# A fused FFN and selective-scan kernel: the scanned states get a third buffer, B's rows lose their fourth, and W_x is loaded in permuted order

## The chip, the cores and the metric

The kernel runs on one core of a Trainium2 chip. The metric is device time in microseconds from one launch, taken as the median of several executions. Beside it stands one profiled execution, whose trace gives the rows below.

## The reference

The kernel computes, for 8 sequences of 1024 tokens with 512 features, `x + ssm(layernorm(x)) + ffn(layernorm(x))`. The FFN part works with weights and activations rounded to a 4-bit grid; the change does not touch it. The part that matters here is the selective scan (D_INNER is 1024 channels, D_STATE is 16 states):

```python
xz = x @ W_in                                    # x_branch, z
xc = silu(causal_conv4(x_branch) + conv_b)
ssm = xc @ W_x                                   # 16 columns B, 16 columns C, 1 column dt
dt = softplus(ssm[..., -1:] + dt_bias);  A = -exp(A_log)
h[t] = h[t-1] * exp(dt * A) + (dt * xc) * B      # per channel and state
y[t] = sum over states of h[t] * C
out  = ((y + xc * D_param) * silu(z)) @ W_out
```

## The kernel before

The program has three phases, one after the other. `phase_w` prepares the FFN weights and some first results (xc, B, C and dt of the very first chunk); `phase_a` does the layer norm and the FFN; `phase_b`, from about 1796 us of the span to its end, does the selective scan. Only `phase_b` changes.

`phase_b` goes over 16 chunks of 512 tokens. Chunks 0, 2, 4 and so on are the first halves of a sequence, chunks 1, 3, 5 and so on the second halves, whose scans start from a carried state. A hardware loop holds two chunks in its body and runs over chunks 2 to 13; the others are written out around it. Each chunk has 32 slots, k = 0 to 31: 2 groups of 4 x 128 channels by 16 states. In one slot, with channels on the partitions and the 512 tokens along the row:

- POOL (`drive`, L1176) makes v = u * B in two instructions of 128x1024, into one of two buffers v; B's row of this state comes by DMA, spread over all partitions, into one of four buffers `b_rep` (`load_b`, L1073).
- ACT (`part`, L1366) makes four tiles decay = exp(dt * A) in PSUM, in three rotating banks.
- DVE (`scan`, L1411) runs four scans of 128x512 into `hs`, one of two buffers by k modulo two. The buffer is free when the transposes (`turned`) and the weighing (`weighed`) of slot k-2 are done, and when, in a first half, ACT has copied its last column (`carried`).
- PE (`turn_states`, L1545) transposes quarters of `hs` into PSUM, and DVE (`add_state`, L1425) multiplies each by C and adds it to `acc`. For 28 of the 32 states the last quarter goes another way: POOL (`weigh`, L1186) multiplies it by C's row into `hw`, and PE (`turn_weighed`, L1555) transposes and sums it.

The order of the work on each engine is written out by hand in tables (`ACT_AT`, `POOL_AT`, `SP_AT`, `MM`). POOL's order in slot k is: `drive(k)`, then `weigh(k-2)`, then extras of that slot, namely a sum and a product for dt and u ("sp", L1205, and "du", L1211) in slots 7, 11, 29 and 31, and one product "y2" (L1201) in slots 3, 4, 22 and 23. PE has `turn_weighed` of slot k nine scan places behind that slot's first scan. ACT has its Silu work, each time between two table loads, behind the decay of scan places 4, 31, 47, 68, 76 and 87 (of 128).

SP issues every DMA, in order. In slot k it issues the extras of its table, then C's row of slot k, then B's row of slot k+3, for which it waits until `drive(k-1)` is done. The load of `x_z` (L1104) stands in slot 31. Before the first chunk SP issues, in this order: dt's row, dt_bias, A_log, B's row 0, half of xc, the first B, C and dt, D_param, W_x, conv_b, B's rows 1 and 2, x_in, half of W_in, the halo, two tiles of taps, the rest of xc, x_z and the other half of W_in. Then come C's row 0 and B's row 3 as the first two loads of slot 0.

W_x arrives in `w_x_raw`, and DVE copies it, three copies at L1397, into `w_x` with the column blocks of B and C exchanged, before its first scan.

Of the kernel before, what the change touches and what calls it, by code (L numbers as in the profile page):

```python
# [20 lines left out]
P = 128  # L21
# [811 lines left out]
def phase_b(nc, ctx, xnt, res, ssm_d, tap_d, xc_d, halo_d, ident, out, W_in, conv_w, conv_b, W_x, A_log, D_param, dt_bias, W_out):  # L833
# [26 lines left out]
    LT = NT - 1  # L860
# [11 lines left out]
        return ctx.enter_context(nc.semaphore(name))  # L872

    w_in, w_out = sb("w_in", [P, KH, 2 * DI]), sb("w_out", [P, GD, D])
    w_x_raw = sb("w_x_raw", [P, ND, NR])
    w_x = sb("w_x", [P, ND, NR])
    tap_bias, dtb, dpar = sb("tap_bias", [P, ND]), sb("dtb", [P, ND]), sb("dpar", [P, ND])
    a_neg = sb("a_neg", [P, ND, NS])
# [7 lines left out]
    u = [sb(f"u{g}", [P, GD, CL]) for g in range(2)]  # L886
    acc = [sb(f"acc{g}", [P, NT, GW]) for g in range(2)]
    v = [sb(f"v{p}", [P, GD, CL]) for p in range(2)]
    h = [sb(f"hs{p}", [P, GD, CL]) for p in range(2)]
    b_rep = [sb(f"b_rep{p}", [P, CL]) for p in range(4)]  # L890
    c_rep = [sb(f"c_rep{p}", [P, P]) for p in range(4)]
    hw = [sb(f"hw{p}", [P, GD, P]) for p in range(2)]
    dt_rep = sb("dt_rep", [P, CL])
# [24 lines left out]
    z_done, z_copied, z_ready, y2_ready = sem("z_done"), sem("z_copied"), sem("z_ready"), sem("y2_ready")  # L918
    yt_done, yt_copied, wo_done, added = sem("yt_done"), sem("yt_copied"), sem("wo_done"), sem("added")
    rt_loaded, rt_stored = ([sem(f"{s}{p}") for p in range(2)] for s in ("rtb_loaded", "rtb_stored"))  # L920
    b_loaded, c_loaded = ([sem(f"{s}_loaded{p}") for p in range(4)] for s in "bc")
    weighed, w_turned, yw_added = sem("weighed"), sem("w_turned"), sem("yw_added")
    v_ready, decay_ready, scanned, turned, summed, carried = (
        sem(s) for s in ("v_ready", "decay_ready", "scanned", "turned", "summed", "carried"))
# [65 lines left out]
    def states_done(c, k, of, per):  # L990
# [60 lines left out]
    def _(sp):  # L1051
# [14 lines left out]

        def load_b(c, k):

            wait(sp, v_ready, c.at(128, 4 * (k - 4) + 4))
            if k % 4 == 0 or k < 3:  # L1070
                wait(sp, ssm_stored, c.at(16, 16))
            row = NS + k % NS
            sp.dma_start(b_rep[k % 4][:, :], ssm_rows(c, row, row + 1).broadcast_to([P, CL])).then_inc(b_loaded[k % 4], 16)  # L1073

        def load_c(c, k):

# [44 lines left out]
        def part(c):  # L1121
            for k in range(SLOTS):
                for what in SP_AT.get(k, ()):
                    move(c, *what)
                if c.exists(NC) and k in weigh_no:
                    load_c(c, k)
                if k + 3 < SLOTS:
                    if c.exists(NC):
                        load_b(c, k + 3)
                elif c.plus(1).exists(NC):  # L1130
                    load_b(c.plus(1), k + 3 - SLOTS)

        c0, c1 = Chunk(0, 0), Chunk(0, 1)
        sp.sem_inc(x_in_loaded, 16)
# [8 lines left out]
        for i in range(0, GD, 2):  # L1143
            sp.dma_start(xc[:, i:i + 2, :], xc_d[:, i:i + 2, :]).then_inc(xc0_loaded[i // 2], 16)
        sp.dma_start(ssm_sb[:, :], ssm_rows(c0, 0, NR)).then_inc(ssm0_loaded, 16)
        for dest, src in ((dpar[:, :], D_param.rearrange("(k p) -> p k", p=P)),
                          (w_x_raw[:, :, :], W_x.rearrange("(k p) n -> p k n", p=P)),
                          (tap_bias[:, :], conv_b.rearrange("(k p) -> p k", p=P))):
            sp.dma_start(dest, src, allow_slow_non_contiguous=True).then_inc(small_loaded, 16)
        for k in range(1, 3):  # L1150
            load_b(c0, k)
        sp.dma_start(x_in[:, :, :], chunk_of(xnt, c1)).then_inc(x_in_loaded, 16)
        sp.dma_start(w_in[:, :, 0:DI], w_in_rows[:, :, 0:DI]).then_inc(w_in_x_loaded, 16)
        sp.dma_start(halo[:, :, :], halo_d).then_inc(halo0_loaded, 16)
# [9 lines left out]
    @block.gpsimd  # L1164
    def _(pool):

        def drive(c, k):

            g = k // NS
            for j in range(0, GD, 2):  # L1170
                if j == 0:
                    wait(pool, b_loaded[k % 4], c.at(128, 16 * (k // 4) + 16))
                if k % NS == 0:
                    wait(pool, u_ready, c.at(8, 4 * g + j + 2))
                wait(pool, scanned, c.at(128, 4 * (k - 2) + j + 2))
                nc.gpsimd.tensor_tensor(v[k % 2][:, j:j + 2, :], u[g][:, j:j + 2, :],  # L1176
                                        b_rep[k % 4][:, :].unsqueeze(1).broadcast_to([P, 2, CL]),
                                        ALU.mult).then_inc(v_ready, 2)

        def weigh(c, k):  # L1180

            w = weigh_no[k]
            wait(pool, c_loaded[w % 4], c.at(4 * NW, 16 * (w // 4) + 16))
            wait(pool, w_turned, c.at(NW, w - 1))
            wait(pool, scanned, c.at(128, 4 * k + 4))
            nc.gpsimd.tensor_tensor(hw[w % 2][:, :, :], h[k % 2][:, :, LT * P:],  # L1186
                                    c_rep[w % 4][:, :].unsqueeze(1).broadcast_to([P, GD, P]),
                                    ALU.mult).then_inc(weighed, 1)
# [36 lines left out]

    @block.scalar
    def _(act):
# [92 lines left out]
        def keep_states(c, k):  # L1320

            g, s = k // NS, k % NS
            wait(act, scanned, c.at(128, 4 * k + 4))
            nc.scalar.activation(carry[:, s, GD * g:GD * g + GD], h[k % 2][:, :, CL - 1], ACT.Copy).then_inc(carried, 1)

        for sem_, count in ((ip_copied, ND), (cv_copied, ND), (halo_kept, ND), (xc_ready, ND), (ssm_copied, 1)):
            act.sem_inc(sem_, count)
# [15 lines left out]
        def first_sums(n):  # L1343

            before = Chunk(0, -1)
            if n == 0:
                act.wait_ge(small_loaded, 48)
                set_d(0)
            elif n == 1:
                extra(before, "ct")  # L1350
            elif n < 6:
                extra(before, "xd", 0, n - 2)
            elif n == 8:
                set_d(1)
# [27 lines left out]
    def _(dve):  # L1382
        dve.wait_ge(a_exp, 1)
        nc.vector.tensor_scalar(a_neg[:, :, :], a_neg[:, :, :], -1.0, None, ALU.mult).then_inc(w_set, 1)
        for half in range(2):
# [5 lines left out]
            dve.wait_ge(xc0_loaded[half], 16)  # L1391
            dve.wait_ge(dt_ready, 2 * half + 2)
            nc.vector.tensor_tensor(u[0][:, two, :], dt[0][:, two, :], xc[:, two, :], ALU.mult).then_inc(u_ready, 2)
        dve.wait_ge(small_loaded, 48)
        for a, b in ((0, NS), (NS, 0), (2 * NS, 2 * NS)):
            n = NS if a < 2 * NS else 1
            nc.vector.tensor_copy(w_x[:, :, a:a + n], w_x_raw[:, :, b:b + n]).then_inc(w_set, 1)  # L1397

        def scan(c, n):
            g, s, j = n // 64, n // 4 % NS, n % 4  # L1400
            k = n // 4
            if j == 0:
                wait(dve, turned, states_done(c, k - 2, [i for i, _ in add_no], ADDS))
                wait(dve, weighed, states_done(c, k - 2, weigh_no, NW))
                if c.second and k < 2:
                    wait(dve, carried, c.in_firsts(32, 2 * NS - 1 + k))
                elif not c.second and k >= 2:
                    wait(dve, carried, c.in_firsts(32, k - 1))
            wait(dve, v_ready, c.at(128, n + 1))
            wait(dve, decay_ready, c.at(128, n + 1))  # L1410
            nc.vector.tensor_tensor_scan(h[k % 2][:, j, :], decay[n % 3][:, :], v[k % 2][:, j, :],  # L1411
                                         carry[:, s, GD * g + j:GD * g + j + 1] if c.second else 0.0,
                                         ALU.mult, ALU.add).then_inc(scanned, 1)

# [36 lines left out]
    def _(pe):  # L1451
# [3 lines left out]
        def products(c, n, unit):  # L1455
# [39 lines left out]
                                              start=first, stop=last), z_done  # L1495
            elif what == "ssm":
                if first and isinstance(o.q, int) and o.c == 1:
                    pe.wait_ge(w_set, 4)
                wait(pe, xc_ready, o.at(ND, unit + 1))
                made, done = nc.tensor.matmul(bank[0:NR, :], w_x[:, unit, :], xc[:, unit, :],  # L1500
                                              start=first, stop=last), ssm_done
# [35 lines left out]
        def turn_states(c, n):  # L1537
# [81 lines left out]
```

## Time and profile before

| what | value |
|---|---|
| median of 3 runs | 5371.71 us (5370.24 to 5372.39) |
| the profiled execution's own time | 5369.77 us |
| its span | 5368.0 us |
| busy, share of the span | PE 92%, DVE 87%, POOL 74%, PEld 61%, ACT 52% |
| mean granted TensorE clock | 0.975 |

The span is the time from the first to the last instruction of the trace. Busy times are of one engine each and lie beside one another; PE's ends are modelled, so its busy time says little about how near it is to its limit. A wait is put down to the instruction that came last by the profile.

### The profile page before, as it was taken

To read this page: it belongs to the slowest core of one execution; us is meant where nothing else is said; L and a number is where in the kernel's file an instruction comes from. 1 tells how busy PE (TensorE), PEld (TensorE's weight loads), DVE (VectorE), ACT (ScalarE), POOL (GpSimd) and SP (SyncE) were. 2 spreads that over 40 slices of the span, in tenths; PEclk is the share of its full clock that TensorE was granted. 3 is DMA by queue.
4 is the path that set the end of the run, shared out by engine and by line. 5 is a ranking of instruction groups with operands and counts; after the bars stand their busy time and mean duration, and the time that the engine had idled before them with its cause. 6 is when DMAs were issued, how large, how long until landed. Compare 5 with 4: busy or idle time off the path is not lost.

```text
span 5368.0 us, 80403 instructions
## 1 busy us (share of the span) xinstructions
PE 4922.4 (92%) x22548; PEld 3279.6 (61%) x22548; DVE 4685.4 (87%) x5838; ACT 2783.6 (52%) x4598; POOL 3950.0 (74%) x2047
## 2 busy tenths in 40 slices
PE   5899999999999799899999989989989998999967
PEld 2688888888888555555555555555555555555544
DVE  9676676676676699999999999999999999999997
ACT  3111111111111476777667676777767766767754
POOL 5233333333323499999999999999999999999996
PEclk9999999999999899999999999999999999999989
DMA  3111111111111323323232332323323233333221
GB/s 117 40 44 39 43 43 39 43 43 39 43 43 37 117 91 98 100 90 100 91 110 89 98 94 91 117 86 100 92 92 111 84 102 99 99 93 98 82 88 64
DMA packets 300128, 427.93 MB, mean 80 GB/s; under 512 B 36513, under 2 KB 130721, under 8 KB 295634
## 3 DMA queue, kind: packets, MB, share of 16 engines
q1 hardware_dynamic: 299730, 423.44, 25.6%
q8 instruction: 150, 2.46, 0.2%
q14 instruction: 248, 2.03, 0.1%
HBM read 350.94 MB, written 72.40 MB: 79 GB/s over the span
## 4 chain that ended last, share of the span: by engine, by line
DVE 19%; issue 15%; PE 15%; POOL 8%; ACT 8%; DVEq 1%; DMA 0%; SPq 0%; POOLq 0%; ACTq 0%
DVE hs L1411 12%; DVE acc L1425 6%; POOL v L1176 5%; PE mm L1476 3%; PE ht L1545 3%; ACT decay L1366 3%; PE mm L1485 3%; PE mm L1533 2%; POOL hw L1186 2%; PE mm L1517 1%; PE yw L1555 1%; DVEq L1020 1%; PE mm L1493 1%; ACT L1262 1%; ACT L1377 1%
## 5 line engine op out<-in xcount | busy, mean ns | idle before, releaser
L1176 POOL TENSOR_TENSOR v<-u,b_rep 128x1024 f32<-128x1024 f32 x1024 | 2401.2, 2363 | 133.2 <-DVE hs L1411 97.3
L1366 ACT ACTIVATE decay<-dt,a_neg 128x512 f32<-128x512 f32 x2048 | 1393.8, 688 | 833.4 <-DVE hs L1411 820.2
L1545 PEld LDWEIGHTS ht<-ident,hs 128*128 128x128 f32 x6400 | 779.0, 144 | 1100.1 <-issue 660.8
L1411 DVE TENSOR_TENSOR_SCAN hs<-decay,carry,v 128x512 f32<-128x512 f32 x1024 | 1281.8, 1268 | 28.4 <-ACT decay L1366 13.5
L1411 DVE TENSOR_TENSOR_SCAN hs<-decay,v 128x512 f32<-128x512 f32 x1024 | 1218.9, 1207 | 58.7 <-POOL hw L1186 17.7
L1545 PE MATMUL ht<-ident,hs 128*128 128x128 f32 x6400 | 1011.7, 282 | 233.1 <-DVE acc L1425 108.0
L1425 DVE SCALAR_TENSOR_TENSOR acc<-ht,c_now,acc 128x512 f32<-128x512 f32 x1600 | 1157.0, 723 | 9.5 <-PE ht L1545 8.8
L686 ACT ACTIVATE sg<-gate 128x512 f32<-128x512 f32 (+1 forms) x192 | 108.1, 563 | 1332.9 <-PE up L732 1332.9
L1186 POOL TENSOR_TENSOR hw<-hs,c_rep 128x512 f32<-128x512 f32 x448 | 571.7, 1276 | 19.2 <-DVE hs L1411 10.4
L1533 PE MATMUL mm<-w_out,yt 128*128 128x512 f32 x1024 | 505.5, 599 | 9.2 <-ACT xb L1247 5.8
L1493 PE MATMUL mm<-w_in,x_z 128*128 128x512 f32 x1024 | 501.4, 597 | 0.0
L1476 PE MATMUL mm<-x_in,w_in 128*128 128x512 f32 x960 | 491.5, 618 | 0.0
L106 POOL TENSOR_TENSOR h<-h,h_small 128x1408 f32<-128x1408 f32 x64 | 166.2, 2596 | 440.8 <-DVE h_small L100 440.8
L1485 PE MATMUL mm<-xb,tap_diag 128*128 128x512 f32 x960 | 466.9, 596 | 6.2 <-ACT rtb L1288 6.2
L151 POOL TENSOR_TENSOR h<-h,h_small 128x1408 f32<-128x1408 f32 x64 | 166.3, 2599 | 333.6 <-DVE h L145 333.6
L631 DVE TENSOR_TENSOR rt<-down,rt 128x512 f32<-128x512 f32 x64 | 44.3, 692 | 323.1 <-PE down L732 323.1
L1555 PE MATMUL yw<-ident,hw 128*128 128x128 f32 x1792 | 281.7, 282 | 47.8 <-DVE acc L1433 45.8
L730 PE MATMUL gate<-gu,xqt 128*128 128x512 f32 (+1 forms) x768 | 300.7, 392 | 5.4 <-DVE xqt L622 5.4
L731 PE MATMUL gate<-gu,xqt 128*128 128x512 f32 (+1 forms) x768 | 288.8, 376 | 0.0
L732 PE MATMUL gate<-gu,xqt 128*128 128x512 f32 (+1 forms) x768 | 288.7, 376 | 0.0
L731 PE MATMUL up<-gu,xqt 128*128 128x512 f32 (+1 forms) x768 | 288.5, 376 | 0.0
L730 PE MATMUL up<-gu,xqt 128*128 128x512 f32 (+1 forms) x768 | 288.5, 376 | 0.0
(156 smaller groups left out, 7972.6 us busy)
## 6 DMA issues: line engine op xcount, KB each, us to landing
b_rep<-ssm_d SPq DMA_DIRECT2D x512, 256.0 KB, 3.5
w_out<-in_L_attn_W_out SPq DMA_DIRECT2D x32, 1024.0 KB, 7.2
rtb<-res_d SPq DMA_DIRECT2D x128, 256.0 KB, 4.2
tap_diag<-tap_d SPq DMA_DIRECT2D x120, 256.0 KB, 3.6
c_rep<-ssm_d SPq DMA_DIRECT2D x448, 64.0 KB, 3.4
xt<-in_L_attn_x SPq DMA_DIRECT2D x64, 256.0 KB, 2.8
xnt_d<-xntb SPq DMA_DIRECT2D x64, 256.0 KB, 2.7
rt<-in_L_attn_x SPq DMA_DIRECT2D x64, 256.0 KB, 2.6
```

The lines of the kernel that those rows point to most:

```text
L730: nc.tensor.matmul(out, left_hi, right_hi, start=(k == 0), stop=False)
L731: nc.tensor.matmul(out, left_hi, right_lo, start=False, stop=False)
L1176: nc.gpsimd.tensor_tensor(v[k % 2][:, j:j + 2, :], u[g][:, j:j + 2, :], b_rep[k % 4][:, :].unsqueeze(1).broadcast_to([P, 2, CL]), ALU.mult ...
L1186: nc.gpsimd.tensor_tensor(hw[w % 2][:, :, :], h[k % 2][:, :, LT * P:], c_rep[w % 4][:, :].unsqueeze(1).broadcast_to([P, GD, P]), ALU.mult) ...
L1366: nc.scalar.activation(decay[n % 3][:, :], dt[g][:, j, :], ACT.Exp, scale=a_neg[:, GD * g + j, s:s + 1]).then_inc(decay_ready, 1)
L1411: nc.vector.tensor_tensor_scan(h[k % 2][:, j, :], decay[n % 3][:, :], v[k % 2][:, j, :], carry[:, s, GD * g + j:GD * g + j + 1] if c.secon ...
L1425: nc.vector.scalar_tensor_tensor(out=acc[g][:, t, :], in0=ht[add_no[k, t] % 2][:, :, :].rearrange("p j d -> p (j d)"), scalar=c_now[c.r % ...
L1476: made, done = nc.tensor.matmul(bank[:, :], w_in[:, k, i * P:(i + 1) * P], x_in[:, k, :], start=first, stop=last), ip_done
L1485: made, done = nc.tensor.matmul(bank[:, skip:], tap_diag[i % 2][:, tap, :], xb[i % 2][:, tap + skip:tap + CL], start=first, stop=last), cv ...
L1493: made, done = nc.tensor.matmul(bank[:, :], x_z[:, k, t * P:(t + 1) * P], w_in[:, k, DI + g * GW:DI + (g + 1) * GW], start=first, stop=las ...
L1533: made, done = nc.tensor.matmul(bank[:, :], left, right, start=first, stop=last), wo_done
L1545: last = nc.tensor.transpose(ht[add_no[k, t] % 2][:, j, :], h[k % 2][:, j, t * P:(t + 1) * P], ident[:, :])
```

## The change

Three edits. The scanned states `hs` get a third buffer, so that the scan of slot k needs the transposes, the weighing and the copy of slot k-3 instead of k-2. B's rows get three buffers instead of four; SP issues the row of slot k+2 in slot k, behind the same wait as before, so each row is issued one slot later than before. At the start this means that B's row 2 is no longer issued ahead of W_in but in slot 0, behind C's row 0. W_x is loaded by three DMAs (B columns, C columns, dt column) straight into `w_x`, and the three DVE copies are gone.

```diff
-    w_x_raw = sb("w_x_raw", [P, ND, NR])
...
-    h = [sb(f"hs{p}", [P, GD, CL]) for p in range(2)]
-    b_rep = [sb(f"b_rep{p}", [P, CL]) for p in range(4)]
+    h = [sb(f"hs{p}", [P, GD, CL]) for p in range(3)]
+    b_rep = [sb(f"b_rep{p}", [P, CL]) for p in range(3)]
...
+    def before_in_three(k):
+
+        return k - 3 if k >= 3 else (30, 31, 29)[k] - SLOTS
...
         def load_b(c, k):
 
-            wait(sp, v_ready, c.at(128, 4 * (k - 4) + 4))
-            if k % 4 == 0 or k < 3:
+            wait(sp, v_ready, c.at(128, 4 * before_in_three(k) + 4))
+            if k < 3:
                 wait(sp, ssm_stored, c.at(16, 16))
...
-                if k + 3 < SLOTS:
+                if k + 2 < SLOTS:
                     if c.exists(NC):
-                        load_b(c, k + 3)
+                        load_b(c, k + 2)
                 elif c.plus(1).exists(NC):
-                    load_b(c.plus(1), k + 3 - SLOTS)
+                    load_b(c.plus(1), k + 2 - SLOTS)
...
+        w_x_rows = W_x.rearrange("(k p) n -> p k n", p=P)
         for dest, src in ((dpar[:, :], D_param.rearrange("(k p) -> p k", p=P)),
-                          (w_x_raw[:, :, :], W_x.rearrange("(k p) n -> p k n", p=P)),
+                          (w_x[:, :, 0:NS], w_x_rows[:, :, NS:2 * NS]),
+                          (w_x[:, :, NS:2 * NS], w_x_rows[:, :, 0:NS]),
+                          (w_x[:, :, 2 * NS:NR], w_x_rows[:, :, 2 * NS:NR]),
                           (tap_bias[:, :], conv_b.rearrange("(k p) -> p k", p=P))):
...
-        for k in range(1, 3):
-            load_b(c0, k)
+        load_b(c0, 1)
...
             if n == 0:
-                act.wait_ge(small_loaded, 48)
+                act.wait_ge(small_loaded, 80)
...
-        dve.wait_ge(small_loaded, 48)
-        for a, b in ((0, NS), (NS, 0), (2 * NS, 2 * NS)):
-            n = NS if a < 2 * NS else 1
-            nc.vector.tensor_copy(w_x[:, :, a:a + n], w_x_raw[:, :, b:b + n]).then_inc(w_set, 1)
...
             if j == 0:
-                wait(dve, turned, states_done(c, k - 2, [i for i, _ in add_no], ADDS))
-                wait(dve, weighed, states_done(c, k - 2, weigh_no, NW))
+                wait(dve, turned, states_done(c, before_in_three(k), [i for i, _ in add_no], ADDS))
+                wait(dve, weighed, states_done(c, before_in_three(k), weigh_no, NW))
                 if c.second and k < 2:
                     wait(dve, carried, c.in_firsts(32, 2 * NS - 1 + k))
-                elif not c.second and k >= 2:
-                    wait(dve, carried, c.in_firsts(32, k - 1))
+                elif not c.second and k >= 3:
+                    wait(dve, carried, c.in_firsts(32, k - 2))
...
                 if first and isinstance(o.q, int) and o.c == 1:
-                    pe.wait_ge(w_set, 4)
+                    pe.wait_ge(small_loaded, 80)
```

All users of `hs` and `b_rep` take their buffer by k modulo three.

## Rows read from the trace of the kernel before

**Rows 1.** Stretches of chunks 4, 5: PE, PEld, DVE, ACT, POOL busy; clock; DMA; GB/s.

```profile
2701.40:2918.60 217.20, 203.00 (x909) 117.83 (x908) 210.55 (x231) 156.22 (x265) 208.49 (x104) 0.98 0.32 100
2918.60:3141.70 223.10, 201.71 (x902) 115.37 (x901) 217.88 (x230) 153.79 (x235) 213.50 (x106) 0.98 0.30 94
```

**Rows 2.** DVE's waits before its scans: releaser, total us, times, longest.

```profile
DVE hs L1411 <- ACT decay L1366: 28.6, 34, 1.7
DVE hs L1411 <- POOL hw L1186: 28.6, 33, 1.5
...
DVE hs L1411 <- PE ht L1545: 10.9, 6, 4.1
```

**Rows 3.** DVE's timeline: scans that waited, chunks 3, 4 and the start of 5.

```profile
2643.10 2.46 DVE L1411 TENSOR_TENSOR_SCAN hs<-decay,carry,v 128x512 f32<-128x512 f32 x2 [0.30 <-POOL hw L1186]
...
2701.37 2.34 DVE L1411 TENSOR_TENSOR_SCAN hs<-decay,v 128x512 f32<-128x512 f32 x2 [3.46 <-POOL v L1176]
...
2756.28 2.34 DVE L1411 TENSOR_TENSOR_SCAN hs<-decay,v 128x512 f32<-128x512 f32 x2 [1.17 <-POOL hw L1186]
...
2783.34 2.34 DVE L1411 TENSOR_TENSOR_SCAN hs<-decay,v 128x512 f32<-128x512 f32 x2 [0.59 <-POOL hw L1186]
...
2864.12 2.34 DVE L1411 TENSOR_TENSOR_SCAN hs<-decay,v 128x512 f32<-128x512 f32 x2 [0.88 <-POOL hw L1186]
...
2918.59 2.46 DVE L1411 TENSOR_TENSOR_SCAN hs<-decay,carry,v 128x512 f32<-128x512 f32 x2 [1.54 <-POOL hw L1186]
```

**Rows 4.** POOL's timeline ahead of slot 8 of chunk 4.

```profile
2750.10 4.68 POOL L1176 TENSOR_TENSOR v<-u,b_rep 128x1024 f32<-128x1024 f32 x2
2754.74 1.27 POOL L1186 TENSOR_TENSOR hw<-hs,c_rep 128x512 f32<-128x512 f32 x1
```

**Rows 5.** DVE's timeline: the same places in chunks 1 and 14, other releasers named.

```profile
2039.26 2.46 DVE L1411 TENSOR_TENSOR_SCAN hs<-decay,carry,v 128x512 f32<-128x512 f32 x2 [1.32 <-PE ht L1545]
...
5062.59 2.34 DVE L1411 TENSOR_TENSOR_SCAN hs<-decay,v 128x512 f32<-128x512 f32 x2 [0.58 <-issue]
```

**Rows 6.** ACT's timeline: the decays behind the Silu work of places 31 and 47.

```profile
2753.97 1.30 ACT L1366 ACTIVATE decay<-dt,a_neg 128x512 f32<-128x512 f32 x2
...
2781.62 1.30 ACT L1366 ACTIVATE decay<-dt,a_neg 128x512 f32<-128x512 f32 x2
```

**Rows 7.** SP's timeline at the end of chunk 3 and in slot 0 of chunk 4.

```profile
2693.34 0.33 SPq L1073 DMA_DIRECT2D b_rep<-ssm_d  x1
...
2701.55 1.30 SPq L1073 DMA_DIRECT2D b_rep<-ssm_d  x1
```

**Rows 8.** The tile view of b_rep: landing of those two loads, in this order.

```profile
DMA to landing us min/median/max: 6.0/6.0/6.0
...
DMA to landing us min/median/max: 4.0/4.0/4.0
```

**Rows 9.** POOL's timeline: slot 1 and the first half of slot 2, chunk 4.

```profile
2698.37 4.65 POOL L1176 TENSOR_TENSOR v<-u,b_rep 128x1024 f32<-128x1024 f32 x2
...
2704.20 2.37 POOL L1176 TENSOR_TENSOR v<-u,b_rep 128x1024 f32<-128x1024 f32 x1
```

**Rows 10.** The start of phase_b on DVE, POOL and SP, from their timelines.

```profile
1815.76 2.61 DVE L1397 COPY w_x<-w_x_raw 128x128 f32<-128x128 f32 x3
...
1837.75 1.22 DVE L1411 TENSOR_TENSOR_SCAN hs<-decay,v 128x512 f32<-128x512 f32 x1 [4.09 <-PE ht L1545]
...
1836.40 1.26 POOL L1186 TENSOR_TENSOR hw<-hs,c_rep 128x512 f32<-128x512 f32 x1 [8.82 <-DMA c_rep<-ssm_d]
...
1820.06 0.45 SPq L1073 DMA_DIRECT2D b_rep<-ssm_d  x1
```

**Rows 11.** The landing of that load of b_rep (row 3).

```profile
DMA to landing us min/median/max: 16.7/16.7/16.7
```

**Rows 12.** Stretches of the start; the last two columns are DMA share and GB/s.

```profile
1808.00:1812.00 4.00, 1.85 (x8) 1.77 (x8) 2.58 (x3) 3.94 (x6) 0.95 (x1) 0.50 0.72 123
...
1820.00:1824.00 4.00, 3.16 (x15) 3.16 (x16) 3.94 (x4) 2.40 (x5) 4.00 (x3) 0.50 1.06 419
```

More of the change, by code:

```diff
@@ L920, in phase_b @@
     rt_loaded, rt_stored = ([sem(f"{s}{p}") for p in range(2)] for s in ("rtb_loaded", "rtb_stored"))
-    b_loaded, c_loaded = ([sem(f"{s}_loaded{p}") for p in range(4)] for s in "bc")
+    b_loaded, c_loaded = [sem(f"b_loaded{p}") for p in range(3)], [sem(f"c_loaded{p}") for p in range(4)]
     weighed, w_turned, yw_added = sem("weighed"), sem("w_turned"), sem("yw_added")
@@ L1067, in load_b @@
         def load_b(c, k):
-            wait(sp, v_ready, c.at(128, 4 * (k - 4) + 4))
-            if k % 4 == 0 or k < 3:
+            wait(sp, v_ready, c.at(128, 4 * before_in_three(k) + 4))
+            if k < 3:
                 wait(sp, ssm_stored, c.at(16, 16))
             row = NS + k % NS
-            sp.dma_start(b_rep[k % 4][:, :], ssm_rows(c, row, row + 1).broadcast_to([P, CL])).then_inc(b_loaded[k % 4], 16)
+            sp.dma_start(b_rep[k % 3][:, :], ssm_rows(c, row, row + 1).broadcast_to([P, CL])).then_inc(b_loaded[k % 3], 16)
         def load_c(c, k):
@@ L1171, in drive @@
                 if j == 0:
-                    wait(pool, b_loaded[k % 4], c.at(128, 16 * (k // 4) + 16))
+                    wait(pool, b_loaded[k % 3], c.at(16 * len(range(k % 3, SLOTS, 3)), 16 * (k // 3) + 16))
                 if k % NS == 0:
@@ L1176, in drive @@
                 nc.gpsimd.tensor_tensor(v[k % 2][:, j:j + 2, :], u[g][:, j:j + 2, :],
-                                        b_rep[k % 4][:, :].unsqueeze(1).broadcast_to([P, 2, CL]),
+                                        b_rep[k % 3][:, :].unsqueeze(1).broadcast_to([P, 2, CL]),
                                         ALU.mult).then_inc(v_ready, 2)
@@ L1185, in weigh @@
             wait(pool, scanned, c.at(128, 4 * k + 4))
-            nc.gpsimd.tensor_tensor(hw[w % 2][:, :, :], h[k % 2][:, :, LT * P:],
+            nc.gpsimd.tensor_tensor(hw[w % 2][:, :, :], h[k % 3][:, :, LT * P:],
                                     c_rep[w % 4][:, :].unsqueeze(1).broadcast_to([P, GD, P]),
@@ L1323, in keep_states @@
             wait(act, scanned, c.at(128, 4 * k + 4))
-            nc.scalar.activation(carry[:, s, GD * g:GD * g + GD], h[k % 2][:, :, CL - 1], ACT.Copy).then_inc(carried, 1)
+            nc.scalar.activation(carry[:, s, GD * g:GD * g + GD], h[k % 3][:, :, CL - 1], ACT.Copy).then_inc(carried, 1)
         for sem_, count in ((ip_copied, ND), (cv_copied, ND), (halo_kept, ND), (xc_ready, ND), (ssm_copied, 1)):
@@ L1402, in scan @@
             if j == 0:
-                wait(dve, turned, states_done(c, k - 2, [i for i, _ in add_no], ADDS))
-                wait(dve, weighed, states_done(c, k - 2, weigh_no, NW))
+                wait(dve, turned, states_done(c, before_in_three(k), [i for i, _ in add_no], ADDS))
+                wait(dve, weighed, states_done(c, before_in_three(k), weigh_no, NW))
                 if c.second and k < 2:
                     wait(dve, carried, c.in_firsts(32, 2 * NS - 1 + k))
-                elif not c.second and k >= 2:
-                    wait(dve, carried, c.in_firsts(32, k - 1))
+                elif not c.second and k >= 3:
+                    wait(dve, carried, c.in_firsts(32, k - 2))
             wait(dve, v_ready, c.at(128, n + 1))
             wait(dve, decay_ready, c.at(128, n + 1))
-            nc.vector.tensor_tensor_scan(h[k % 2][:, j, :], decay[n % 3][:, :], v[k % 2][:, j, :],
+            nc.vector.tensor_tensor_scan(h[k % 3][:, j, :], decay[n % 3][:, :], v[k % 2][:, j, :],
                                          carry[:, s, GD * g + j:GD * g + j + 1] if c.second else 0.0,
@@ L1544, in turn_states @@
             for j in range(GD):
-                last = nc.tensor.transpose(ht[add_no[k, t] % 2][:, j, :], h[k % 2][:, j, t * P:(t + 1) * P], ident[:, :])
+                last = nc.tensor.transpose(ht[add_no[k, t] % 2][:, j, :], h[k % 3][:, j, t * P:(t + 1) * P], ident[:, :])
             last.then_inc(turned, 1)
```

## The prediction

> **What bounds the kernel now.** I read the page first: only `phase_b` is touched, and it fills the span from about 1796 us on. The view of stretches, cut at the first scans of chunks 4, 5 and 6, shows who sets the pace there [rows 1]: DVE is busy 210.55 us of 217.20 and 217.88 of 223.10, so it idles 6.65 and 5.22 us; POOL is busy 208.49 and 213.50, close behind; ACT has 60 us free. PE's 203 us are modelled ends and say less. So DVE's queue is the path, a chunk can gain no more than DVE's idle time, about 12 us for a pair of chunks, and POOL has only some 9 us a chunk before it takes over.
>
> Next the waits of DVE before its scans [rows 2]: decay of ACT 28.6 us, the weighing on POOL 28.6 us in 33 waits, PE's transposes 10.9 us in 6. The timeline of DVE shows where [rows 3]. A pair of chunks repeats: 0.88 us at slot 24 of a first half, 1.54 at slot 0 of the second half, 0.30 at its slot 24, 3.46 where the loop body begins again, 1.17 at slot 8 and 0.59 at slot 12. Except for the 3.46 they stand behind POOL's extras of slots 7, 11, 22, 23, 29 and 31. POOL's order explains them: two instructions of v, then the weighing of slot k-2, on which the scan of slot k waits only for its buffer [rows 4].
>
> **The third state buffer.** It replaces the wait on slot k-2's weighing by one on slot k-3's, which POOL did before v of slot k. The removed waits are the 28.6 us of [rows 2] and four that carry another name at the same places: 1.32 us at slot 0 of chunk 1, with a twin in chunk 15, and 0.58 at slot 24 of chunk 14, with a twin in chunk 0 [rows 5]. Sum: 28.6 + 2 x 1.32 + 2 x 0.58 = 32.4 us. By places it is 0.88 + 1.54 + 0.30 + 1.17 + 0.59 = 4.48 us a pair, and seven pairs make 31.4.
>
> Do the next waits let it through? Three are late next.
> - v. At slot 8 POOL's pair starts at 2750.10; its first half ends at 2750.10 + 2.34 = 2752.44, 3.84 us ahead of the scan at 2756.28 [rows 3, 4]. That lead is the weighing plus half of the v pair, so it is the same wherever the weighing decides. POOL doesn't speed up, so gains that follow each other before POOL next waits for DVE eat the lead: 1.17 + 0.59 = 1.76 in a first half, leaving 2.08; 0.88 + 1.54 = 2.42 over the border to a second half, leaving 1.42. All pass.
> - decay. Behind the Silu work ACT's pair starts at 2753.97, so the first is ready at about 2754.62; DVE would scan at 2756.28 - 1.17 = 2755.11, 0.49 later. At slot 12: ready 2782.27, wanted 2783.34 - 0.59 = 2782.75, 0.48 later [rows 3, 6]. These decays hang on DVE's own scans, so the 0.5 us doesn't shrink as gains add up. Passes, narrowly. The 28.6 us of waits on decay stay as they are.
> - PE. It works in order, and `turn_weighed` stands nine scan places behind its slot, so PE wants `hw` about one scan (1.2 us) after DVE starts slot k+2. Where DVE runs 2.42 us ahead, PE stands about 1.2 us, and where it runs 1.76 ahead 0.6 us. The add that needs PE's next transpose comes two places later, which covers it. Bounds: nothing, or all passed on, 8 x 1.2 + 7 x 0.6 = 14 us. I take 2 us given back, near the lower end because of those two places.
>
> The 3.46 us isn't a buffer wait: POOL's weighing of slot 30 ends at the start of its next v, 2698.37, 3.0 us before that scan [rows 3, 9]. Nothing of the change reaches it; I book no gain there.
>
> **B's rows a slot later.** In slot k SP issues row k+2 where it issued row k+3, with the same wait ahead of it and the same C loads, stores and x_z before it. So row 1 of a chunk now goes where row 2 went: 2693.34, landing in 6.0, at 2699.34 [rows 7, 8]. Slot 1's v starts today at 2698.37 [rows 9], so POOL waits 0.97 us. Row 2 goes at 2701.55, lands in 4.0, at 2705.55, against 2704.20: 1.35 us, at the loop's jump alone. DVE's slots last (2783.34 - 0.59 - 2756.28) / 4 = 6.6 us [rows 3], so it scans slot 2 at about 2701.37 + 13.2 = 2714.6, and v's first half would end at 2705.55 + 2.37 = 2707.9, nearly 7 us before. The cover is POOL's lead there; cost nothing. Without the cover it is 16 x 0.97 + 5 x 1.35 = 22 us. At the other slots, by the same arithmetic along SP's and POOL's timelines, the row still lands over 2 us before its v starts, and nothing is late.
>
> **W_x without a copy, and the start.** The copies took 2.61 us ahead of DVE's first scan [rows 10]. They are hidden: DVE stood 4.09 us before the scan of slot 2, which named PE but started as `hw` of slot 0 ended, 1836.40 + 1.26, and that had stood 8.82 us for C's row 0 behind W_in [rows 10]. So the 2.61 us only lengthen that stand; without that cover they would be a gain of 2.61. What counts is when slot 2 can start. B's row 2 is now issued behind C's row 0, where row 3 was: 1820.06 + 16.7 = 1836.8 [rows 10, 11]. Its v's first half adds 2.34 [rows 4]: 1839.1, against a scan at 1837.75: +1.4 us. To this come the two more W_x loads. While the three of today with 1024 short runs each (D_param, W_x, conv_b) pass, the queue moves 123 GB/s instead of 419 for 4 us [rows 12]: lost 4 x (1 - 123/419) = 2.8 us, 0.94 a load, so two more cost 1.9 and push back all that follows. Start: 1.4 + 1.9 = +3.3 us. Bounds: +1.4 if they cost nothing, +7.0 if each costs the whole 2.8. I take 0.94, as the kinds are alike.
>
> The Trainium skill (DMA: Bandwidth & Descriptors, Rules for kernel authors and Bandwidth) speaks against this edit: join small transfers, for below 64 KB one pays mostly overhead; its table has 0.95 us for 64 KB and 0.68 for 4 KB. By it the extra pieces cost an estimated 1.6 us, and the start would be +3.0.
>
> PE waits for the W_x load instead of the copies only at chunk 1's product, more than 100 us later; ACT's wait for the small loads stands behind its first decay, and 1.9 us more of it lies within the start's stand.
>
> **Sum.** -32.4 + 2.0 + 3.3 = -27.1 us. Span 5368.0 - 27.1 = 5340.9; own time 5369.77 - 27.1 = 5342.7. The median of the runs is 1.94 above that execution, so 5371.71 - 27.1 = 5344.6.
>
> **Rivals.**
> 1. *Given back in part.* PE's stands pass on, or the 0.5 us at the Silu places isn't there: PE's upper bound of 14 instead of 2 and a start of +7.0 give -32.4 + 14 + 7 = -11, 5360. For it: four engines coupled in order, with small margins. Against: the two places. Chance 0.13.
> 2. *Given back whole.* B's rows of slots 1 and 2 make POOL late by 22 us in all, and it can't regain that, being within 9 us a chunk of full; with PE's 14 the gain is gone: 5375, no change. Against: POOL stands ahead by 7 us at just that place. Chance 0.08.
> 3. *Slower.* Row 1 lands beside x_z as late as row 3 beside W_in, 16.7 us: 2693.34 + 16.7 + 2.34 = 2712.4, while DVE wants it at 2701.37 + 6.6 = 2708.0: 4.4 us in each of 16 chunks, 70 - 27 = +43, 5415. It costs from a landing of 12.3 us on, and cancels the gain from about 14.0. Against: 6.0 measured at that very place. Chance 0.03.
> 4. *More.* The waits on decay shrink too, as POOL and PE are disturbed less: half of 28.6, so 5330. For it only that engines are coupled; against, these waits hang on ACT's table loads. Chance 0.05.
> 5. *My forecast*, 5337 to 5352 as its own range: 0.71.
>
> The range 5336 to 5356 leaves out rivals 2, 3 and 4 and about half of 1. A change within 0.2% (10.7 us), about what a measurement of this kernel can tell from none, comes from rival 2 and a little of 1. Faster 0.87, same 0.10, slower 0.03.
>
> **What the profile after would show.** Right: no scan waits for `hw`; DVE's waits on decay stay near 28.6 us; v's first half ends less than 3.6 us before the scan at slots 0, 8, 12 and 24, down to about 1.4 at slot 0 of second halves; POOL's first v of slot 1 stands for a DMA about 1 us; slot 2 of chunk 0 starts about 3.3 us later than now; chunks are about 2 us shorter. Wrong: waits of scans on v or decay at slots 0, 8 or 12, adds that wait for PE, or a start that loses more than 7 us.

## The result: 5359.1 us, and what the profile after shows

| what | value |
|---|---|
| the changed kernel, median of 13 runs | 5359.12 us (5355.23 to 5361.21) |
| the kernel before, 13 runs beside them | 5370.24 us (5368.26 to 5372.52) |
| ratio | 0.9978, 95% interval 0.997 to 0.9987 |
| the profiled execution's own time, span | 5360.15 us, 5358.4 us |

The change makes the kernel 11.1 us faster. The forecast was 27.1 us (5344.6, range 5336 to 5356): the sign is right, the size is not.

Page, part 1, of the changed kernel:

```profile
PE 4918.4 (92%) x22548; PEld 3285.4 (61%) x22548; DVE 4683.7 (87%) x5835; ACT 2778.3 (52%) x4598; POOL 3950.6 (74%) x2047
```

The same stretches as in [rows 1], cut at the first scans of chunks 4, 5 and 6:

```profile
2705.11:2920.56 215.45, 201.94 (x911) 118.15 (x912) 210.31 (x231) 155.68 (x265) 211.13 (x105) 0.98 0.33 101
2920.56:3142.04 221.48, 200.98 (x900) 114.89 (x899) 217.82 (x230) 153.56 (x235) 211.27 (x105) 0.99 0.29 94
```

DVE works as long as before. The two chunks are 1.8 and 1.6 us shorter, and of that 1.5 and 1.6 us are idle time of DVE (5.14 and 3.66 us are left of 6.65 and 5.22). Its waits, which answer to [rows 2]:

```profile
DVE hs L1412 <- ACT decay L1371: 29.4, 36, 1.5
...
DVE acc L1426 <- PE ht L1546: 16.7, 18, 6.7
DVE hs L1412 <- POOL hw L1191: 13.8, 6, 2.3
DVE hs L1412 <- issue: 13.0, 6, 2.8
...
DVE hs L1412 <- PE ht L1546: 5.8, 5, 2.0
```

The forecast said that no scan waits for `hw`. Of 33 such waits 6 are left, but each is 2.3 us long where the longest was 1.5. (Slot 0 of chunks 1 and 15 waits 1.95 and 1.97 us at the same place, under other names.) DVE's timeline shows where, at the places of [rows 3] (the loop's jump, slots 8, 12 and 24 of chunk 4, slot 0 of chunk 5):

```profile
2705.11 2.34 DVE L1412 TENSOR_TENSOR_SCAN hs<-decay,v 128x512 f32<-128x512 f32 x2 [2.02 <-issue]
...
2758.78 2.33 DVE L1412 TENSOR_TENSOR_SCAN hs<-decay,v 128x512 f32<-128x512 f32 x2
...
2785.35 2.34 DVE L1412 TENSOR_TENSOR_SCAN hs<-decay,v 128x512 f32<-128x512 f32 x2
...
2865.43 2.33 DVE L1412 TENSOR_TENSOR_SCAN hs<-decay,v 128x512 f32<-128x512 f32 x2
...
2920.56 2.46 DVE L1412 TENSOR_TENSOR_SCAN hs<-decay,carry,v 128x512 f32<-128x512 f32 x2 [2.26 <-POOL hw L1191]
```

Slots 8, 12 and 24 no longer wait. Slot 0 of the second half does, for 2.26 us instead of 1.54. POOL's timeline at that place:

```profile
2914.39 4.66 POOL L1181 TENSOR_TENSOR v<-u,b_rep 128x1024 f32<-128x1024 f32 x2
2919.02 1.25 POOL L1191 TENSOR_TENSOR hw<-hs,c_rep 128x512 f32<-128x512 f32 x1
2920.24 4.66 POOL L1181 TENSOR_TENSOR v<-u,b_rep 128x1024 f32<-128x1024 f32 x2
```

The pair at 2914.39 is v of slot 0, and the weighing at 2919.02 is that of slot 30 of the chunk before. The scan starts as this ends. The code says why. The buffer is k modulo three within a chunk, and a chunk has 32 slots, which is not a multiple of three: slot 0 takes buffer 0, which slot 30 had, and slot 1 takes buffer 1, which slot 31 had. So at two slots of each chunk, the seam, the buffer is still only two slots old. The line `(30, 31, 29)[k] - SLOTS` of `before_in_three` says just this.

**Where the 14 us are.** One execution's span also holds phases that the change does not touch. Their length is seen in the issue of phase_b's first load:

```profile
1802.01 0.34 SPq L1141 DMA_DIRECT2D dt_rep<-ssm_d  x1
```

Before, it stood at 1798.55. From there to the end of the span is 5368.0 - 1798.55 = 3569.45 us before and 5358.4 - 1802.01 = 3556.39 after, 13.1 less. I call this stretch phase_b's length and use it beside the medians. In parts, from the first scans of chunks 1 and 15: the start has lost 3.5 us (2046.26 - 1802.01 = 244.25, against 2039.26 - 1798.55 = 240.71); the seven pairs of chunks from 1 to 15 have gained 16.6 us (3060.91 against 3077.51), 2.37 a pair; the rest is even. The forecast had 4.48 a pair. The seam's wait of 2.26 us is nearly all that is missing: 4.48 - 2.26 = 2.22. Of it 1.54 is the old wait, which was never removed, and 0.72 is most of the 0.88 that slot 24 gained and slot 0 gave back.

Two smaller parts nearly cancel, so that 2.22 and 2.37 lie so close partly by luck. Added up from scan to scan over chunks 1 to 14, slots 7, 11 and 23, behind which the removed waits stood, are 20.8 us shorter, and slot 31 of first halves, ahead of the seam, is 5.3 us longer. The wait at the loop's five jumps fell as well, from 3.46, 3.11, 2.67, 3.15 and 3.29 us to 2.02, 1.83, 2.37, 2.81 and 2.03: 4.6 us that nobody had forecast. Small stands at many places took back the other 3.5: 20.8 - 5.3 + 4.6 - 3.5 = 16.6.

### The profile page after: what moved, and what is told of

Its sections match the earlier page's. It is cut to its first block, busy times and chain, and to the rows that moved or that the text cites. A ratio compares the mean times of both kernels' runs of the same rounds, so it can differ in the third digit from the quotient of the medians.

```text
span 5358.4 us, 80481 instructions
## 1 busy us (share of the span) xinstructions
PE 4918.4 (92%) x22548; PEld 3285.4 (61%) x22548; DVE 4683.7 (87%) x5835; ACT 2778.3 (52%) x4598; POOL 3950.6 (74%) x2047
## 4 chain that ended last, share of the span: by engine, by line
PE 18%; DVE 17%; issue 13%; ACT 8%; POOL 7%; DMA 1%; DVEq 1%; SPq 1%; POOLq 0%; ACTq 0%
DVE hs L1412 11%; DVE acc L1426 6%; PE mm L1534 4%; POOL v L1181 4%; PE ht L1546 4%; ACT decay L1371 3%; PE mm L1477 3%; PE mm L1486 3%; PE mm L1494 2%; PE mm L1518 1%; POOL hw L1191 1%; PE yw L1556 1%; DMA b_rep<-ssm_d 1%; DVEq L1023 1%; ACT L1267 1%
## 5 line engine op out<-in xcount | busy, mean ns | idle before, releaser
L1412 DVE TENSOR_TENSOR_SCAN hs<-decay,carry,v 128x512 f32<-128x512 f32 x1024 | 1284.3, 1271 | 32.4 <-ACT decay L1371 14.7
L1412 DVE TENSOR_TENSOR_SCAN hs<-decay,v 128x512 f32<-128x512 f32 x1024 | 1222.0, 1210 | 35.5 <-ACT decay L1371 14.7
L1426 DVE SCALAR_TENSOR_TENSOR acc<-ht,c_now,acc 128x512 f32<-128x512 f32 x1600 | 1162.9, 727 | 17.8 <-PE ht L1546 16.7
```

The costliest lines, as they stand in the source:

```text
L1412: nc.vector.tensor_tensor_scan(h[k % 3][:, j, :], decay[n % 3][:, :], v[k % 2][:, j, :], carry[:, s, GD * g + j:GD * g + j + 1] if c.secon ...
L1426: nc.vector.scalar_tensor_tensor(out=acc[g][:, t, :], in0=ht[add_no[k, t] % 2][:, :, :].rearrange("p j d -> p (j d)"), scalar=c_now[c.r % ...
```

## The experiments

All kernels were timed beside the kernel before, and each interval is against that. The intervals of the change, seam18 and start_b overlap, so these three are told apart by their traces more than by their times. Three theories stand against each other. *Seam* (in the later texts also *border*): the gain is missing because slots 0 and 1 of a chunk still wait on the slot two back. *Coupling*: PE's stands for POOL's work give the gain back. *B-row*: the later loads of B's rows do. Phase_b's length is from each one's profiled execution, one for each kernel; "before" is the median beside it.

| kernel | median us | before | ratio (95%) | phase_b |
|---|---|---|---|---|
| the change | 5359.12 | 5370.24 | 0.9978 (0.997 to 0.9987) | 3556.39 |
| wx_only | 5372.33 | 5371.21 | 1.0002 (0.9993 to 1.0011) | 3571.13 |
| two_states | 5378.99 | 5371.21 | 1.0014 (1.0005 to 1.0023) | 3576.49 |
| seam8 | 5367.02 | 5371.21 | 0.9992 (0.9983 to 1.0001) | 3564.14 |
| seam18 | 5354.68 | 5371.21 | 0.9968 (0.9956 to 0.998) | 3552.61 |
| y2_only | 5358.74 | 5369.72 | 0.9979 (0.997 to 0.9988) | 3557.40 |
| seam18_y2 | 5341.86 | 5369.72 | 0.9947 (0.9933 to 0.996) | 3536.42 |
| start_b | 5354.04 | 5369.72 | 0.9969 (0.9958 to 0.998) | 3552.76 |
| seam18_y2_start | 5335.18 | 5369.72 | 0.9934 (0.992 to 0.9947) | 3533.58 |
| seam18both_y2_start | 5335.23 | 5369.57 | 0.9939 (0.9925 to 0.9952) | 3532.43 |

**wx_only** is the kernel before with the W_x part of the change alone.

```diff
-                          (w_x_raw[:, :, :], W_x.rearrange("(k p) n -> p k n", p=P)),
+                          (w_x[:, :, 0:NS], w_x_rows[:, :, NS:2 * NS]),
+                          (w_x[:, :, NS:2 * NS], w_x_rows[:, :, 0:NS]),
+                          (w_x[:, :, 2 * NS:NR], w_x_rows[:, :, 2 * NS:NR]),
...
-            nc.vector.tensor_copy(w_x[:, :, a:a + n], w_x_raw[:, :, b:b + n]).then_inc(w_set, 1)
```

> The kernel before with W_x loaded straight by three loads and no copies, nothing else. By my prediction's price the two more loads push C's row 0 back by 1.9 us, and the 2.6 us of the copies are hidden behind it: 5372. If the loads cost nothing at the landing: 5370. If the copies are not hidden: 5368. The trace of the changed kernel has its first load of the scan phase 3.5 us later than the kernel before; if that comes with the code of the scan phase it shows here too, if it is a spread between executions it does not.

Measured: no change that can be told, 5372.33 against 5371.21. The median lies at the highest of the times expected, but the interval is too wide to tell 2 us. The trace can. Its rows of the first load of phase_b and of slot 2's scan:

```profile
1800.77 0.34 SPq L1137 DMA_DIRECT2D dt_rep<-ssm_d  x1
...
1839.83 2.34 DVE L1409 TENSOR_TENSOR_SCAN hs<-decay,v 128x512 f32<-128x512 f32 x2 [3.20 <-issue]
```

The scan starts 1839.83 - 1800.77 = 39.06 us after the load; before it was 1837.75 [rows 10] - 1798.55 = 39.20. Two more loads of short runs cost nothing that is seen there, and neither did the copies. SP's rows of B's row 1 and C's row 0, and the landings of these two loads, show why:

```profile
1813.11 1.05 SPq L1072 DMA_DIRECT2D b_rep<-ssm_d  x2
...
1819.82 3.44 SPq L1078 DMA_DIRECT2D c_rep<-ssm_d  x1
```

```profile
DMA to landing us min/median/max: 4.4/4.4/4.4
...
DMA to landing us min/median/max: 18.6/18.6/18.6
```

B's row 1, right behind the small loads, lands 1813.11 + 4.4 - 1800.77 = 16.7 us after the first load of phase_b, where it was 14.7 before: 2.0 us later. C's row 0, behind W_in, lands after 37.7 us, where it was 37.8. By then the delay is made up, and C's row 0 is what slot 2 hangs on.

**two_states** is the changed kernel with two state buffers again; B's rows stay in three and W_x goes straight.

```diff
-    h = [sb(f"hs{p}", [P, GD, CL]) for p in range(3)]
+    h = [sb(f"hs{p}", [P, GD, CL]) for p in range(2)]
```

(with the buffer k modulo two at the scan, the weighing, the transposes and the carry, and their waits on slot k-2)

> The changed kernel with two state buffers again (k modulo two, waits on slot k-2), B's rows in three buffers and W_x loaded straight. It shows what these two edits cost without the gain. Seam theory: all 32 us of waits on the weighing are back, the start costs 3.3 us: 5370 + 3 = 5373, POOL standing 1 to 1.4 us for a row of B at slot 1 of first halves without a scan being late. B-row theory: late rows cost the scans some 1 us a chunk, 5370 + 3 + 16 = 5389. Coupling theory: 5373.

Measured: 5378.99, 6.7 us above wx_only (5.4 in phase_b's length). The B-row theory's 5389 does not come, but it is more than the seam theory's 5373. Most of it is the start: with two buffers the scan of slot 2 waits for the weighing of slot 0, which stands behind v of the late row 2, as DVE's and POOL's rows show.

```profile
1841.04 2.34 DVE L1418 TENSOR_TENSOR_SCAN hs<-decay,v 128x512 f32<-128x512 f32 x2 [8.27 <-POOL hw L1197]
```

```profile
1835.08 4.65 POOL L1187 TENSOR_TENSOR v<-u,b_rep 128x1024 f32<-128x1024 f32 x2 [13.27 <-issue]
1839.68 1.27 POOL L1197 TENSOR_TENSOR hw<-hs,c_rep 128x512 f32<-128x512 f32 x1
```

Relative to its first load (1797.61) that scan starts at 43.43, 4.4 us later than in wx_only. From the first scan of chunk 1 to that of chunk 15 the two kernels take the same time, 3078.98 us here and 3079.05 in wx_only; the last 1.0 us is in chunk 15. So over fourteen chunks B's later rows cost nothing in sum, which is what speaks against the B-row theory.

B's rows do move one wait. At the loop's five jumps wx_only stands 2.78 to 3.34 us and this kernel 2.05 to 2.33; the first of each, at chunk 4:

```profile
2702.68 2.34 DVE L1409 TENSOR_TENSOR_SCAN hs<-decay,v 128x512 f32<-128x512 f32 x2 [3.34 <-POOL v L1178]
```

```profile
2704.81 2.34 DVE L1418 TENSOR_TENSOR_SCAN hs<-decay,v 128x512 f32<-128x512 f32 x2 [2.06 <-issue]
```

The two kernels differ in B's rows alone, so the shorter stand at the jump comes from that edit. With two state buffers it is lost again at other places.

The third state buffer alone, this kernel against the change, is worth 19.9 us (in phase_b's length 20.1).

**seam8** and **seam18** are the changed kernel with the buffers counted from slot 8 or from slot 18, so that the two slots whose buffer is two slots old are 8 and 9, or 18 and 19. Nothing else differs.

```diff
-    def before_in_three(k):
-
-        return k - 3 if k >= 3 else (30, 31, 29)[k] - SLOTS
+    def h_at(k):
+        return (k - 18) % SLOTS % 3
...
+    def last_in(at, k):
+        return next(k - d for d in range(1, SLOTS) if at((k - d) % SLOTS) == at(k))
...
-            nc.vector.tensor_tensor_scan(h[k % 3][:, j, :], decay[n % 3][:, :], v[k % 2][:, j, :],
+            nc.vector.tensor_tensor_scan(h[h_at(k)][:, j, :], decay[n % 3][:, :], v[k % 2][:, j, :],
```

> The same with the seam at slot 8, so that slots 8 and 9 find their buffer two slots old: the two-slot distance now stands behind POOL's extras of slot 7. Seam theory: slot 0 of second halves gains as in the run with slot 18 (down to 5341), but slot 8 waits for the weighing of slot 6: 1.17 us in seven first halves, and in eight second halves 2.42 of lead less the 0.45 us by which the weighing was early there, about 1.95; 8 + 16 = 24 us more, about 5365. Coupling theory: 5359, as wherever the seam stands. B-row theory: 5359.

> The changed kernel with the three state buffers counted from slot 18 instead of slot 0: buffer (k - 18) mod 32 mod 3. 32 is no multiple of 3, so two slots of each chunk must find their buffer only two slots old; in the changed kernel these are slots 0 and 1, here slots 18 and 19, where POOL is over 7 us ahead. B's rows as in the changed kernel. Seam theory (the gain is lost at the seam: the wait for the weighing at slot 0 of second halves stays and takes back what slot 24 gave, 2.26 us a time): the waits of scans on the weighing vanish, 8 x 2.26 = 18 us less than the changed kernel, about 5341. Coupling theory (PE's stands and the small leads give it back whatever the buffers do): waits move to decay and to PE's transposes, time within 5 us of the changed kernel's 5359. B-row theory (the rows that arrive late at slots 1 and 2 hold POOL): as the changed kernel, 5359.

Measured: seam8 5367.02, slower than the change, as only the seam theory has it. That it comes so near that theory's 5365 is luck in part: the 24 us of waits at slot 8 came to 16.0, and the 5341 that they were added to was too low, as seam18 shows. Slot 8 stands behind POOL's extras in both halves, and the waits move there (seam8's waits, and its scan of slot 8 of chunk 4):

```profile
DVE hs L1418 <- POOL hw L1197: 16.0, 13, 2.6
```

```profile
2762.05 2.34 DVE L1418 TENSOR_TENSOR_SCAN hs<-decay,v 128x512 f32<-128x512 f32 x2 [1.96 <-POOL hw L1197]
```

seam18, where POOL stands well ahead, has no wait for `hw` left. Yet it measured 5354.68, and not the 5341 of the seam theory: 4.4 us better than the change, not 18. That is what the coupling theory had written down: within 5 us of 5359, with the waits moved to PE's transposes. Its stretches of chunks 4 and 5, and its waits:

```profile
2704.76:2918.15 213.39, 200.82 (x908) 118.01 (x909) 210.32 (x230) 154.89 (x264) 208.87 (x103) 0.99 0.32 99
2918.15:3141.29 223.14, 201.06 (x903) 115.35 (x900) 218.01 (x232) 154.54 (x237) 213.99 (x107) 0.98 0.30 96
```

```profile
DVE hs L1418 <- ACT decay L1377: 32.5, 38, 1.6
DVE acc L1432 <- PE ht L1552: 31.8, 27, 7.0
```

Chunk 4 is 2.1 us shorter than after the change, chunk 5 1.7 us longer. The adds of DVE wait 31.8 us for PE, not 16.7. And PE waits for POOL (PE's waits):

```profile
PE mm L1530 <- POOL sz L1212: 24.4, 14, 2.4
```

The timelines of PE, POOL and DVE at slot 3 of chunk 5 show the chain:

```profile
2937.79 2.35 POOL L1212 TENSOR_TENSOR sz<-acc,sz 128x1024 f32<-128x1024 f32 x1
```

```profile
2940.29 0.63 PE L1530 MATMUL mm<-ident,sz 128*128 128x128 f32 x4 [2.32 <-POOL sz L1212]
2940.75 1.88 PE L1483 MATMUL mm<-x_in,w_in 128*128 128x512 f32 x4
2942.47 0.60 PE L1552 MATMUL ht<-ident,hs 128*128 128x128 f32 x4
```

```profile
2943.11 0.75 DVE L1432 SCALAR_TENSOR_TENSOR acc<-ht,c_now,acc 128x512 f32<-128x512 f32 x1 [1.11 <-PE ht L1552]
```

POOL's extra product y2 ends at 2940.14. PE, which takes its work in order, wants it 2.32 us sooner and stands; its next transposes come late; DVE's add waits for them. At slot 3 of the eight second halves these waits of adds come to 14.7 us, from 0.2 to 2.9 in one. Added up from scan to scan over chunks 1 to 14, slot 31 of first halves is 16.3 us shorter than after the change, and slot 3 of second halves 15.5 us longer: what the seam gave up came back there almost whole. In the changed kernel the wait at the seam held DVE back just ahead of this place and hid it: there, by PE's waits, y2 costs PE little:

```profile
PE mm L1524 <- POOL sz L1206: 5.0, 5, 1.8
```

**y2_only** and **seam18_y2** move that product one slot earlier, in the changed kernel and in seam18.

```diff
-    POOL_AT = {3: [("y2", 1, 0)], 4: [("y2", 1, 1)], 7: [("sp", 1, 0), ("du", 1, 0)],
+    POOL_AT = {2: [("y2", 1, 0)], 4: [("y2", 1, 1)], 7: [("sp", 1, 0), ("du", 1, 0)],
```

> The changed kernel with one job moved: POOL's multiplication y2 for tile (1, 0) stands in slot 2 instead of slot 3. Border theory (the gain is missing because slots 0 and 1 of each chunk still wait for the buffer of two slots ago): the border wait of 2.3 us in second halves stays and keeps DVE where it was, so no change, 5359. Coupling theory (PE, held in order by POOL's y2 at slot 3, gives the gain back even here): the 5.0 us of PE's waits for y2 go and the 16.7 us of DVE's waits for transposes shrink with them, 5350 or less. Bad case: y2 two microseconds earlier makes slot 3's v late, 5370.

> The kernel with the border of the state buffers at slot 18, and y2 (1, 0) in slot 2 instead of slot 3. Coupling theory for the half of the gain that moving the border did not bring (PE stands 2.4 us for y2 in 14 waits, then DVE's adds stand 1.84 us for PE at slot 3 of each of 8 second halves): these 14.7 us go, 5354.7 - 14.7 = 5340. Rival (the lost time is B's row or decay, and the add is only where it shows): as before the move, 5353 to 5356, with the wait at another name.

Measured: y2_only 5358.74, no change, though PE's waits for y2 fall from 5.0 us to 1.6:

```profile
PE mm L1524 <- POOL sz L1206: 1.6, 1, 1.6
```

So in the changed kernel the coupling is not what gives the gain back. seam18_y2 comes to 5341.86, 12.8 us below seam18 (16.2 in phase_b's length), where 14.7 were expected. Its waits of DVE's adds, of PE, and its stretches of chunks 4 and 5:

```profile
DVE acc L1432 <- PE ht L1552: 19.5, 19, 8.5
```

```profile
PE mm L1530 <- POOL sz L1212: 1.4, 1, 1.4
```

```profile
2697.11:2910.11 213.00, 199.67 (x906) 116.80 (x907) 210.21 (x231) 154.96 (x264) 208.31 (x103) 0.99 0.33 99
2910.11:3131.88 221.77, 203.09 (x907) 116.72 (x906) 217.92 (x231) 154.42 (x237) 213.67 (x107) 0.98 0.32 97
```

The two edits together give 17 us; singly they give 4.4 and 0.4. The waits are two gates in a row: opening one alone leaves most of the time at the other.

**start_b** is the changed kernel with B's row 2 of chunk 0 loaded behind row 1 again, ahead of W_in.

```diff
         load_b(c0, 1)
+        load_b(c0, 2)
...
-                    if c.exists(NC):
+                    if c.exists(NC) and not (isinstance(c.q, int) and c.c == 0 and k == 0):
                         load_b(c, k + 2)
```

> The changed kernel with B's row 2 of chunk 0 loaded ahead of W_in again, behind row 1, and the three W_x loads as in the change. Start theory (slot 2 of chunk 0 stands for B's row 2, 1.3 us, and PE's lateness adds 1.9 us by slot 4): the 3.2 us come back, 5356; the scan of slot 2 starts 39.2 us after phase_b's first load, where the changed kernel has 40.5. Rival (the start is made up for before the chunk ends): no change, 5359.

Measured: 5354.04, 5.1 us below the change (3.6 in phase_b's length, 3.7 of it before chunk 1), against 3.2 expected. The changed kernel's start, on SP, POOL and DVE:

```profile
1824.56 0.52 SPq L1076 DMA_DIRECT2D b_rep<-ssm_d  x1
```

```profile
1840.15 4.65 POOL L1181 TENSOR_TENSOR v<-u,b_rep 128x1024 f32<-128x1024 f32 x2 [13.86 <-issue]
```

```profile
1842.54 2.34 DVE L1412 TENSOR_TENSOR_SCAN hs<-decay,v 128x512 f32<-128x512 f32 x2 [4.72 <-POOL v L1181]
...
1849.87 0.75 DVE L1426 SCALAR_TENSOR_TENSOR acc<-ht,c_now,acc 128x512 f32<-128x512 f32 x1 [1.45 <-PE ht L1546]
```

Here v of slot 2 stands for B's row 2, the scan for v, and two adds later for PE. In start_b the scan of slot 2 has no wait and starts 1835.96 - 1798.14 = 37.8 us after the first load, which is sooner than the 39.2 that I expected:

```profile
1798.14 0.34 SPq L1141 DMA_DIRECT2D dt_rep<-ssm_d  x1
```

```profile
1835.96 1.21 DVE L1413 TENSOR_TENSOR_SCAN hs<-decay,v 128x512 f32<-128x512 f32 x1
```

With the row there in time, the third buffer frees slot 2 from the weighing that waits for C's row 0, which the kernel before could not.

**seam18_y2_start** joins the three edits.

> All three edits together: border of the state buffers at slot 18, y2 (1, 0) in slot 2, B's row 2 of chunk 0 ahead of W_in. If the three costs add up: 5340 - 3.2 = 5337, near the time forecast for the change itself. If they share a cover: 5345 or more.

Measured: 5335.18, ratio 0.9934 (0.992 to 0.9947), faster than both kernels: 34.5 us below the one before and 23.9 below the change. The three add up as expected. No scan waits for `hw`. The largest sum of waits before scans is that on decay:

```profile
DVE hs L1419 <- ACT decay L1378: 32.7, 39, 1.6
```

**seam18both_y2_start** moves the seam of B's three rows to slot 18 too.

```diff
     def b_at(k):
-        return (k - 0) % SLOTS % 3
+        return (k - 18) % SLOTS % 3
```

> The kernel of the three edits with the border of B's rows moved from slot 0 to slot 18 as well, so that row 1 of a chunk no longer waits for v of the slot just before it. If POOL's stands for B's row at slot 1 (about 1 us each) are covered by its lead, as the prediction has it: the same time, 5335. B-row theory (these stands are passed on to DVE): up to 16 x 1.0 = 16 us less, 5320 to 5330.

Measured: 5335.23, the same. But the run did not take away what it was to test: in both kernels v waits for a B row six times, 6.0 us in all, as in the change, always at slot 1 of the loop's first halves. So it says nothing on what these waits cost. That POOL's lead covers them is seen from the traces, where no scan behind chunk 0 waits for v (in these two kernels and in the change), and from two_states, where chunks 1 to 14 take as long as in wx_only. But for the start, the B-row theory falls by that.

## Why the prediction was wrong

**The step that failed** is the first of the third state buffer: "It replaces the wait on slot k-2's weighing by one on slot k-3's". That holds at 30 of 32 slots. At slot 0 of second halves, which I had counted at 1.54 us a pair plus the twins in chunks 1 and 15, the wait stays two slots deep and grows to 2.26. Of 4.48 us a pair 2.37 were measured, about 15 us less over seven pairs; the whole miss in phase_b is 27.1 - 13.1 = 14.0. By places, the forecast booked 7 x 1.54 = 10.8 us of gain at the seam, and 5.3 us of loss came. The number to look for stood in the diff, `(30, 31, 29)[k] - SLOTS`. Moving the seam (seam8 against seam18, and seam18_y2) shows the cause: the waits go where the seam goes.

**The next waits.** v and decay let the gains through, as said: slots 8, 12 and 24 start with no wait that the view shows, and the waits on decay are 29.4 us against 28.6. But the margin of decay at slot 12, which was said not to shrink, did:

```profile
2784.56 1.30 ACT L1371 ACTIVATE decay<-dt,a_neg 128x512 f32<-128x512 f32 x2
```

Its first decay is ready at 2784.56 + 0.65 = 2785.21, and DVE is free for the scan at 2785.26: 0.05 us to spare instead of 0.48. Between the first scans of slots 11 and 12 lie 2785.35 - 2778.08 = 7.27 us, where slot 7 takes 7.09.

**PE, 2.0 us given back.** In the changed kernel this is not refuted: y2_only wins nothing. But the reasoning missed the place. I looked at PE's wait for `hw` and not at its wait for y2, 2.4 us in 3 waits before. Had the seam not been there, this term would have been 12.8 to 16.2 us instead of 2, as seam18_y2 against seam18 shows, which is about rival 1's upper bound of 14. So the forecast had two faults, of which the first hid the second: without the seam's wait the result would have been near seam18's 5354.7. That lies in the range that was given, but only by luck, with the term for PE wrong by 10.8 us or more.

**B's rows.** Right in kind: "POOL's first v of slot 1 stands for a DMA about 1 us". After the loop's jump it is this row of POOL, with no scan late behind it:

```profile
2704.95 4.67 POOL L1181 TENSOR_TENSOR v<-u,b_rep 128x1024 f32<-128x1024 f32 x2 [1.37 <-DMA b_rep<-ssm_d]
```

It happens in six places, not in sixteen; rivals 2 and 3 are out. By two_states against wx_only the rows cost nothing in sum behind the start.

**The start, +3.3 us.** Measured 3.5, but by other terms. Row 2 behind C's row 0 cost 40.53 - 39.20 = 1.3 us at slot 2 (forecast 1.4; after, 1842.54 - 1802.01 = 40.53). The W_x loads, forecast at 1.9, cost nothing at slot 2 (wx_only): the size was right for B's row 1 right behind them, 2.0 us, but it was wrong that they "push back all that follows", as C's row 0 did not come later. In their place the adds of slots 2 and 3 stood for PE and passed on 1.9 us. The Trainium skill (DMA: Bandwidth & Descriptors, Rules for kernel authors and Bandwidth) led to an estimate of 1.6 us for the extra pieces, from a table of loads issued by GpSimd where these are issued by SP; wx_only bears it out at B's row 1 (2.0 us) and not at slot 2 (-0.14 us).

**The loop's jump**, where I booked no gain, fell from 3.46 [rows 3] to 2.02 us, and by 4.6 us over five jumps. "Nothing of the change reaches it" was wrong: by two_states against wx_only it is the edit of B's rows that shortens this stand. What of the rest is the jump itself was not tried alone. These 4.6 us are a part of the gain that came without having been forecast.

## What to carry to other kernels

When a rotation goes from two buffers to three, ask whether three divides the period after which the counting starts again. If it does not, the last slots before the border lend their buffers too early, and the rotation is only as deep there as it was; count from a slot where the freeing engine stands far ahead, as at slot 18 here, where no scan waited for the weighing. The Trainium skill (Perfetto Trace Analysis, Optimization Strategy) reads a gap that keeps coming back on the busiest engine as a possible lack of buffers; the 2.3 us at every second half were such a gap, at one slot of a chunk only, though the buffers had been added. And before booking a removed wait as a gain, list for every in-order engine the next thing it waits for at that place, with its lead: here POOL's y2 was up to 2.4 us late for PE as soon as DVE ran freely.

## What the runs showed of the hardware

Phases that no kernel here touches differ by over 4 us from one execution to another: phase_b's first load stands between 1797.61 (two_states) and 1802.01 (the change). A span taken from a single profile is thus off by that much for a change in a later phase, and the length from a fixed row of that phase leaves this difference out: by it the change is worth 13.1 us, by spans 9.6, by medians 11.1.

Three loads of W_x in place of one, each with 1024 short runs, made the load right behind them land 2.0 us later (B's row 1, 16.7 against 14.7 us after phase_b's first load), and C's row 0, with nine loads in between, both halves of W_in among them, no later (37.7 against 37.8). A low rate while such loads pass, 123 GB/s against 419 [rows 12], is thus a delay for the next transfers; here it did not reach one that stood behind several MB of others.
